# Head products in pairs, gathers three tiles ahead, and the last base sum on VectorE, in a fused Mamba-2 and mixture-of-experts kernel

### What is the reference?

```python
xn = layernorm(x)
# branch 1: Mamba-2, then a mixture of experts
h = rmsnorm(xn, norm_mamba_w)
z, xBC, dt = split(h @ in_proj_w.T)             # 512, 640, 8 columns
xBC = silu(causal_conv4(xBC) + conv_b)          # depthwise
xs, B, C = split(xBC)                           # 512 = 8 heads x 64, 64, 64
dt = softplus(dt + dt_bias)
def step(h, inp):                               # scan over 256 tokens, per head
    dA = exp(dt_t * -exp(A_log))
    h = h * dA + dt_t * x_t[..., None] * B_t
    return h, einsum('bhpn,bn->bhp', h, C_t)
y = ys + D * xs
h1 = rmsnorm(y * silu(z), ssm_norm_w) @ out_proj_w.T + xn
xf = rmsnorm(h1, norm_moe_w)
vals, idx = top_k(xf @ gate_w.T, 2)             # 8 experts, two for each token
out1 = h1 + sum_k softmax(vals)[k] * (silu(xf @ w1[idx_k].T) @ w2[idx_k].T)
# branch 2: a dense FFN
y = relu(xn @ up_w) ** 2 @ down_w + (xn @ expert_weight) * sum(top_k(xn @ gate, 2))
out2 = layernorm(y) * ln_gamma + ln_beta
return x + out1 + out2
```

### What does the change do?

It has three parts. The head products are issued for two heads at a time: TensorE waits for the second head's matrix, issues both heads' products with the first 128 tokens, then both heads' with the second 128, and the down products between them are regrouped (2, 4, 4, 3 for the pairs). VectorE's scans are in the same order as before. GpSimd gathers three tiles ahead of the tile in work and not two, into the same two buffers, so that gather `t + 3` waits for the transpose of tile `t + 1`, and the gather of tile 5 is issued ahead of the first scatter. The two operations that make the last batch's base move from GpSimd to VectorE. The tables of slots get one more column.

```diff
-MTA = MT + 2
+MTA = MT + 3
...
@@ GpSimd, expert tiles
             norm_pow(BATCH, fr[:], fve[:], s["fve_ready"], s["fr_ready"])
             gather(chain, 4, 0, 2)
-            gp.wait_ge(s["fn_ready"], HALF * BATCH)
-            chain.link(gp.tensor_tensor(sh[:], sh[:], gamma.unsqueeze(1).to_broadcast(by_half), ALU.mult))
-            gp.wait_ge(s["residual_ready"], 2)
-            gp.tensor_tensor(sh[:], sh[:], h1[:], ALU.add).then_inc(s["base_ready"], 1)
+            gather(chain, 5, 1, 2)
...
             def body(t, par, m):
                 chain = Count(gp, s["pool"], done + 2 * t + 1, wait_alone)
-                gather(chain, t + 2, par, m + 2 - par)
+                gather(chain, t + 3, 1 - par, m + 2)
                 scatter(chain, t - 1, idx_out[1 - par], eo[1 - par], False)
...
@@ TensorE, heads
-            BETWEEN = (1, 1, 2, 2, 2, 2, 2, 1)
+            BETWEEN = (2, 4, 4, 3)
...
-                for hd in range(NH):
-                    pe.wait_ge(s["M_ready"], NH * b + hd + 1)
-                    m = L[:, hd % RING, :]
-                    cols = slice(hd * HD, (hd + 1) * HD)
-                    lo, at = (hd % 2) * HD, (hd // 2 % 2) * SEQ
-                    yb = pY[hd // 4]
-                    pe.matmul(yb[lo:lo + HD, at:at + SEQ], xdt[:, 0, cols], m[:, 0:SEQ], start=True, stop=False)
-                    pe.matmul(yb[lo:lo + HD, at + P:at + SEQ], xdt[:, 1, cols], m[:, SEQ:SB], start=False, stop=True)\
-                        .then_inc(s["y_ps"], 1)
-                    more = 1 if last else BETWEEN[hd]
+                for pair in range(NH // 2):
+                    heads = (2 * pair, 2 * pair + 1)
+                    pe.wait_ge(s["M_ready"], NH * b + heads[-1] + 1)
+                    at, yb = (pair % 2) * SEQ, pY[pair // 2]
+                    for hd in heads:
+                        lo = (hd % 2) * HD
+                        pe.matmul(yb[lo:lo + HD, at:at + SEQ], xdt[:, 0, hd * HD:(hd + 1) * HD],
+                                  L[:, hd % RING, 0:SEQ], start=True, stop=False)
+                    for hd in heads:
+                        lo = (hd % 2) * HD
+                        pe.matmul(yb[lo:lo + HD, at + P:at + SEQ], xdt[:, 1, hd * HD:(hd + 1) * HD],
+                                  L[:, hd % RING, SEQ:SB], start=False, stop=True).then_inc(s["y_ps"], 1)
+                    more = 2 if last else BETWEEN[pair]
...
-                    if hd == 1 and not last:
+                    if pair == 0 and not last:
                         project_dt(i)
...
@@ VectorE, expert tiles
                 if m is None and t == 1:
                     ffn_norm(LASTB)
+                    last_base()
                 weigh(t - 1, eo[1 - par], m is None)
...
+            def last_base():
+
+                ve.wait_ge(s["fn_ready"], HALF * BATCH)
+                ve.tensor_tensor(sh[:], sh[:], gamma.unsqueeze(1).to_broadcast([P, HALF, D]), ALU.mult)\
+                    .then_inc(s["scaled_last"], 1)
+                ve.wait_ge(s["scaled_last"], 1)
+                ve.wait_ge(s["residual_ready"], 2)
+                ve.tensor_tensor(sh[:], sh[:], h1[:], ALU.add).then_inc(s["base_ready"], 1)
```

More of the change, by code:

```diff
@@ L246, in build @@
             ld_x0 ld_x1 ld_x2 lg_ps lg_ready ln_ready M_ready o_ps parts_ready oh_ready pool pw_ready rank_ps relu_ready residual_ready
-            rmoe_ready rr_ready rssm_ready scaled_ready scattered sh_ready slot_ready sq_ready ssq2_ready ssq_ps
+            rmoe_ready rr_ready rssm_ready scaled_ready scaled_last scattered sh_ready slot_ready sq_ready ssq2_ready ssq_ps
             ssq_ready tab_ps tile_ready u_ready up_ps vtab_ready w1_hi_ready w1_ready wexp_ps wo_ready wslot_ready
@@ L550, in _ @@
             scatter(chain, used - 1, idx_last, eo_last, False)
-            wait_alone(gp, gathered[0], 16 * ((used + 3) // 2))
-            wait_alone(gp, gathered[1], 16 * ((used + 2) // 2))
+            wait_alone(gp, gathered[0], 16 * ((used + 4) // 2))
+            wait_alone(gp, gathered[1], 16 * ((used + 3) // 2))
             wait_alone(gp, s["scattered"], 16 * used)
```

### What did one profiled run look like?

How to read it: one execution, slowest core, us unless ns; L and a number is a source line. 1 busy time by engine, 2 the same in 40 slices (tenths; PEclk the granted TensorE clock), 3 DMA queues, 4 the chain that set the end, 5 groups by cost and what they waited for, 6 DMA issues and landing times.

```text
span 361.6 us, 6326 instructions
## 1 busy us (share of the span) xinstructions
PE 319.8 (88%) x1684; PEld 262.3 (73%) x1685; DVE 254.5 (70%) x526; ACT 181.8 (50%) x303; POOL 140.3 (39%) x192
## 2 busy tenths in 40 slices
PE   1999999999999999978836899489999999999980
PEld 1888678776887668754624689378988898898870
DVE  3297957495576867487679888628878878887860
ACT  1756433823626526620212875437567657757720
POOL 4420144303441135301013756445546545554631
PEclk9999999989999999989975999879999999999996
DMA  7929997300211003010590500312221321322221
GB/s 244 361 72 393 410 380 216 117 25 0 59 58 58 1 0 117 0 58 2 163 331 15 157 19 32 42 31 41 32 44 29 44 44 29 42 39 35 30 42 15
DMA packets 21932, 34.57 MB, mean 96 GB/s; under 512 B 1568, under 2 KB 17504, under 8 KB 21920
## 3 DMA queue, kind: packets, MB, share of 16 engines
q1 hardware_dynamic: 17984, 28.92, 23.5%
q0 software_dynamic: 3936, 5.51, 9.3%
HBM read 29.41 MB, written 5.01 MB: 95 GB/s over the span
## 4 chain that ended last, share of the span: by engine, by line
PE 71%; DVE 7%; POOL 7%; issue 6%; ACT 4%; DMA 2%; POOLq 0%; DVEq 0%; ACTq 0%
PE bank L757 30%; PE bank L1027 8%; PE bank L859 8%; PE bank L1036 7%; PE bank L911 5%; PE bank L1017 4%; PE bank L875 3%; PE bank L912 2%; POOL xn L499 1%; PE bank L768 1%; POOL sh L537 1%; POOL out L517 1%; PE bank L993 1%; PE bank L832 1%; ACT w2s L629 1%
## 5 line engine op out<-in xcount | busy, mean ns | idle before, releaser
L757 PE MATMUL bank<-xhT,dense 128*128 128x256 f32 x272 | 63.9, 393 | 0.0
L757 PEld LDWEIGHTS bank<-xhT,dense 128*128 128x128 f32 x272 | 53.2, 198 | 8.0
L1377 DVE TENSOR_TENSOR w_lo<-w1s,w_hi 128x1024 fp32r<-128x1024 f32 x42 | 50.1, 1235 | 4.3 <-ACT w_hi L700 2.9
L700 ACT CAST w_hi<-w1s 128x1024 fp32r x42 | 42.0, 1048 | 10.8 <-DVE tile_ei L1360 9.3
L517 POOL DMA_INDIRECT out<-xf,idx_out x19 | 31.0, 1633 | 42.1 <-DVE xf L1438 39.5
L713 ACT CAST w_hi<-w2s 128x1024 fp32r x20 | 21.0, 1048 | 45.6 <-PE bank L1036 45.4
L1027 PE MATMUL bank<-w2s,xres_h1T 128*128 x160 | 39.4, 390 | 1.5 <-DVE xres_h1T L1392 0.9
L859 PE MATMUL bank<-dense,w2s 128*128 128x256 f32 x128 | 40.1, 431 | 0.0
L499 POOL DMA_INDIRECT xn<-xf_s,idx_in x22 | 28.5, 1295 | 18.5 <-POOL idx_in L496 18.2
L757 PE MATMUL bank<-w_hi,xT_hi 128*128 128x512 f32 x80 | 33.3, 416 | 0.9 <-DVE xT_lo L1368 0.9
L1027 PEld LDWEIGHTS bank<-w2s,xres_h1T 128*128 128x128 f32 x160 | 29.7, 196 | 5.8 <-issue 2.4
(11 more groups left out here) (201 smaller groups left out, 624.4 us busy)
## 6 DMA issues: line engine op xcount, KB each, us to landing
w1s<-in_w1T SPq DMA_DIRECT2D x8, 1024.0 KB, 15.7
w2s<-in_w2T SPq DMA_DIRECT2D x8, 1024.0 KB, 11.3
dense<-da_s SPq DMA_DIRECT2D x8, 512.0 KB, 4.5
dense<-in_in_projT SPq DMA_DIRECT2D x1, 1160.0 KB, 6.7
dense<-in_up SPq DMA_DIRECT2D x1, 1024.0 KB, 8.8
dense<-in_down SPq DMA_DIRECT2D x1, 1024.0 KB, 11.3
xf_s<-xf SPq DMA_DIRECT2D x4, 256.0 KB, 2.2
out<-sh SPq DMA_DIRECT2D x4, 256.0 KB, 2.4
```

Of the source, the lines that this page charges most:

```text
L700: act.copy(w1_hi[:, par:par + 1, k], w1s[:, bass.ds(e, 1), k]).then_inc(s["w1_hi_ready"], 1)
L757: ins = pe.matmul(out_, l, r, start=(n == 0), stop=(n == len(pairs) - 1))
L1377: ve.tensor_tensor(w1_lo[:, par:par + 1, k], w1s[:, bass.ds(e, 1), k], w1_hi[:, par:par + 1, k].bitcast(F32), ALU.subtract).then_inc(s["w1 ...
```

### What were the times without the change?

| | before |
|---|---|
| median of 3 runs | 362.25 us (359.95 to 363.72) |
| profiled execution, its time | 363.59 us |
| profiled execution, its span | 361.6 us |
| TensorE busy | 319.8 us (88%) |
| VectorE busy | 254.5 us (70%) |
| ScalarE busy | 181.8 us (50%) |
| GpSimd busy | 140.3 us (39%) |
| chain that ended last, share on TensorE | 71% |
| granted TensorE clock, mean | 0.953 |

### What happened to the run time?

Run time went down by 3.6%.

The kernel takes 350.23 us (348.70 to 350.59, four executions) where it took 362.99 us (359.95 to 365.12): the ratio is 0.964, with a 95% interval of 0.958 to 0.970. The profiled executions are 363.59 us before and 348.70 us after, their spans 361.6 and 346.7 us. Medians and ranges count every execution, while the ratios and their intervals leave out the slow ones, more than 1.5% above the fastest of their kernel.

A forecast was written before the change was run, and what follows sets the result against it. The prediction took TensorE to bound the kernel in both places where the change acts. It summed 362.25 - 6.9 (hole) + 0.5 (VectorE) - 3.5 (heads) = 352.4 us and predicted 352 us, range 348.5 to 356.5.

The forecast's parts named there:

- The hole in the expert tiles: TensorE's wait for the sixth tile's gather should close, because that gather is issued before the base sum and the scatters.
- The size of the hole: At the sixth tile in the expert tiles: 5.57 us wait plus 1.33 us lost in the next eight matmuls, 6.9 us.
- The charge on VectorE: VectorE takes over the last batch's base sum, two operations of about 0.68 us, 1.4 us; 0.5 us charged.
- The heads: In the scan of heads, paired products partly overlap: 0.5 us off each 1.58 us pair, 3.5 us over 16 pairs.
- this loss at the first pair of each batch: In the scan of heads, some gain is lost where each batch's first pair waits for the second head's matrix.
- The way to a slower kernel: Gathers wait for transposes and hold scatters, delaying 15 later tiles 0.9 us each: 13.5 us, about 366; slower chance 0.04.

### Why was the prediction right in its sum and wrong in two of its steps?

**The measured outcome.** The kernel went from 362.99 to 350.23 us, a gain of 12.8 us, where 352 us had been forecast. Both parts of the gain were forecast too small, so no error hid another. It has two causes that add. With the heads back to one at a time and the rest of the change kept, the kernel took 355.14 us (ratio 0.976 to the kernel before), so the expert-tile part is worth about 8.7 us by the times and 6.3 us by that kernel's trace; with the pairs alone it took 357.25 us (ratio 0.985), so the pairs are worth about 5.3 us. In the expert tiles the cause is the base sum's move from GpSimd to VectorE: with that move and the pairs, and the gathers left two tiles ahead, the kernel took 350.30 us, which can't be told from the whole change. By the times this kernel stands clear of the one with the pairs alone (ratio 0.958 to 0.975 against 0.980 to 0.991), while the one with the pairs and the earlier gathers (353.58 us, 0.967 to 0.983) overlaps both; the traces separate all three. The stretch from the first gather to the last tile's down product took, in us (one trace of each):

| kernel | first gather | last down product | stretch |
|---|---|---|---|
| before | 195.53 | 348.33 | 152.80 |
| heads in pairs alone | 187.63 | 342.26 | 154.63 |
| pairs, gathers three ahead | 188.48 | 338.41 | 149.93 |
| pairs, base sum on VectorE | 187.79 | 334.31 | 146.52 |
| all three, the changed kernel | 187.81 | 333.45 | 145.64 |

With the heads in pairs, the earlier gathers alone are worth 4.7 us, the moved sum alone 8.1 us, and both together 9.0 us.

**The hole in the expert tiles closes: right, but put down to the wrong part.** The prediction said that the hole closes because the gather is issued ahead of the base sum and the scatters, and took the sum's move to VectorE as a charge alone. With the gathers two tiles ahead and the base sum on VectorE, TensorE's wait for that tile was 0.23 us. With the gathers three ahead and the base sum on GpSimd the kernel took 353.58 us: the wait for the gather was gone, but the first scatter came late, VectorE waited 4.60 us to reuse its buffer, and TensorE 2.35 us for VectorE. What held both back was the 5.97 us that GpSimd spent on the sum, ahead of the scatters, which can't start before the sum is stored, and of the gather behind them. Moving the sum brings scatters and gather forward together: the sixth gather is then issued 220.01 - 187.79 = 32.2 us after the first, where it was 232.66 - 195.53 = 37.1 us. The sum takes 1.38 us on VectorE.

**The size of the hole: 6.9 us forecast, 7.8 in the traces.** The prediction added the wait of 5.57 us and the 1.33 us that the next eight matmuls lost. Before, the down products of neighbouring tiles started 13.49 and then 8.34 us apart; after, each 7.02 us. (13.49 - 7.02) + (8.34 - 7.02) = 7.8 us. So the sum missed 0.9 us that the tiles lost beyond the wait and those eight matmuls, most of it at the transposes: from their start to the down product it was 236.66 - 235.69 = 0.97 us, where 0.21 us is usual. The clock was part of the loss. By the busy time in stretches, kernel before, the granted clock (the column after the engines) was 0.70 and 0.82 on average in the stretches of the hole and behind it. In finer slices it was 0.50, the level of 1.2 GHz, from 233 to 239, which holds the transposes and most of the eight matmuls; TensorE had been idle since 230.1. From 240 on it was whole again:

```profile
230.00:236.00 6.00, 0.43 (x3) 0.29 (x2) 4.03 (x5) 1.33 (x3) 4.27 (x6) 0.70 0.28 44
236.00:245.00 9.00, 8.72 (x45) 7.27 (x43) 3.43 (x5) 3.83 (x6) 3.88 (x6) 0.82 0.18 29
...
233.00:234.00 1.00, 0.00 (x0) 0.00 (x0) 1.00 (x1) 0.00 (x0) 0.95 (x2) 0.50 0.17 24
238.00:239.00 1.00, 1.00 (x4) 0.73 (x4) 0.00 (x0) 0.00 (x0) 0.61 (x2) 0.50 0.12 16
240.00:242.00 2.00, 2.00 (x20) 2.00 (x19) 0.44 (x1) 0.56 (x1) 0.00 (x0) 1.00 0.00 0
```

**The charge on VectorE: 0.5 us forecast, about 0.1 found.** The two operations took 0.69 us each, as the row of the same shape (0.68 us) had promised. From the first to the third down product the trace after shows 216.05 - 201.52 = 14.53 us, and the trace before 223.17 - 208.74 = 14.43.

**The heads: right mechanism, mis-sized.** The prediction took a third off each pair of 1.58 us and 3.5 us in all, with 7 as the most, though 16 pairs at its own 0.5 us make 8. The two heads run wholly side by side: a pair takes 0.81 us, a half off. With both heads of a pair put on the same half of the array's columns the pair took 1.44 us and the kernel 357.76 us; with the same order of instructions on separate halves, 0.80 us and 350.25 us. So the columns are the cause, and not the fewer waits or switches: one head at a time took 355.14 us, less than the pairs on the same half. "TensorEngine Tiling (Array Packing)" of the Trainium skill says under Key Properties that tiles of the array operate independently, loads and matmuls both; these two kernels agree, at 0.80 against 1.44 us for a pair.

**Why 16 pairs at 0.77 us each did not give 12.3 us.** VectorE's scans and its other work between them set the pace once TensorE is fast. By the waits of TensorE, first the kernel before, then the one after (us in total, times, longest us), its waits for VectorE's products of a head rose by 8.3 us, from 3.1 to 11.4:

```profile
PE bank L911 <- DVE w2s L1219: 3.1, 2, 1.8
```

```profile
PE bank L908 <- DVE w2s L1219: 11.4, 8, 3.1
```

The prediction looked for this loss at the first pair of each batch. The first pairs waited 0.29, 0.71 and 3.12 us in three of the batches and not at all in the third, 4.1 us together; the other 7.3 us fall on later pairs, such as the 1.34 us before the third pair of the third batch. VectorE's own wait became shorter: before the change it stood at the fourth and the eighth head of each batch until TensorE had finished them. By the waits of VectorE, before and after, that wait fell by 10.4 us:

```profile
DVE w2s L1225 <- PE bank L912: 15.6, 8, 2.9
```

```profile
DVE w2s L1225 <- PE bank L912: 5.2, 4, 1.4
```

In the profiled pair the expert tiles' first gather starts 7.7 us earlier, which is more than 12.3 - 8.3 = 4.0. Part of the difference is in the down products, which take less time in four groups than in eight: 0.96 + 2.00 + 1.92 + 1.40 = 6.28 us in the third batch against 7.00 us before. The rest of it stays open. By the times of the kernel with the pairs alone the gain is 5.3 us (3.2 to 7.4 by the interval of its ratio); in its trace the first gather is 7.9 us earlier, and 1.8 us of that is lost again in the expert tiles, whose hole it still has. That the forecast of 3.5 us came near is luck in part: it had both too small a gain for each pair and too small a loss behind them (4.5 of 8 us, where it was 7.0 of 12.3).

**The way to a slower kernel did not come.** It was that a gather which waits for the transpose of the tile before it would delay each of 15 later tiles by 0.9 us, through the scatter behind it. The down products of neighbouring tiles start 7.02 us apart in the changed kernel (216.05, 223.07, 230.09), which is TensorE's pace, with no wait for a gather or a scatter between them, and the kernel with the gathers two tiles ahead is not faster (350.30 against 350.23 us).

### What carries over to other kernels?

When an engine waits for a gather that stands in a queue, add up what stands ahead of it in that queue: here it was two scatters and, ahead of them, 5.97 us of plain vector work that a neighbouring, busier engine did in 1.38 us. Moving that work left 0.8 us for a deeper prefetch to gain, and the prefetch alone turned the wait for a gather into a shorter wait for a scatter. Products that fill half of the array's columns are worth issuing next to each other on opposite halves; price a pair at the duration of one product, and then look for the engine that feeds them: here TensorE's new waits for VectorE came to 8.3 us, and of 12.3 us the pairs gave 5.3.

### What did the runs show of the hardware?

A 64-column fp32 product next to one on the other 64 columns was free: four matmul records took 0.65 us, as two did, and this held whether the two heads' instructions alternated or followed each other whole (0.81 and 0.80 us for a pair).

The base sum's second operation took 4.68 us on GpSimd in the kernel before and 1.29 us in the kernel with the base sum back on GpSimd behind the sixth gather, on the same 128x512 operands. In the first case VectorE ran its own operations with two inputs from SBUF over the same stretch at their usual speed, 1.21 us for one and 2.35 us for two:

```profile
215.13 1.21 DVE L1384 TENSOR_TENSOR w_lo<-w2s,w_hi 128x1024 fp32r<-128x1024 f32 x1
216.26 2.35 DVE L1377 TENSOR_TENSOR w_lo<-w1s,w_hi 128x1024 fp32r<-128x1024 f32 x2
```

In the second it was VectorE's operation, begun at 216.78 beside GpSimd's at 216.75, that took 2.34 us in place of 1.22. This looks as if one waits for the other, and who waits differs. "SBUF — State Buffer" of the Trainium skill describes this under Who interferes with whom: a VectorE instruction with two SBUF inputs contends with a GpSimd instruction that reads SBUF, and one of them blocks. The two cases agree with it (4.68 against 1.29 us, and 2.34 against 1.22), but that this overlap is the cause is not shown: no kernel here took it away by itself.
